# Scores from two float32r terms in 32-row tiles of the array, in place of three bf16 terms

**Profile.** One profiled execution on the slowest core, in us unless ns is written; L12 is line 12 of the kernel. 1 busy time (PEld: TensorE's weight loads), 2 busy tenths in 40 slices (PEclk: granted clock), 3 DMA queues, 4 the chain that ended last, 5 costly groups with the idle time before them and its releaser, 6 DMA issues.

```text
span 726.7 us, 13234 instructions
## 1 busy us (share of the span) xinstructions
PE 649.8 (89%) x3580; PEld 305.4 (42%) x3581; DVE 497.5 (68%) x875; ACT 414.8 (57%) x845; POOL 260.2 (36%) x405
## 2 busy tenths in 40 slices
PE   4468999999979999999899999599999999999894
PEld 2223332433323243333233323122488888888622
DVE  8967678778747867878998777367544444444375
ACT  1002776786746777677576677377644444444491
POOL 6331005105100610510436665773043444444440
PEclk9855999999989999999999999799999999999997
DMA  6451052150323225122024124210112212112193
GB/s 170 141 174 63 2 99 87 65 121 24 98 90 64 87 84 101 60 82 64 2 95 142 48 89 134 65 53 28 27 56 59 58 58 58 58 55 59 34 246 102
DMA packets 62852, 58.13 MB, mean 80 GB/s; under 512 B 6108, under 2 KB 58844, under 8 KB 61260
## 3 DMA queue, kind: packets, MB, share of 16 engines
q1 hardware_dynamic: 58488, 48.72, 24.1%
q0 software_dynamic: 4320, 8.89, 3.7%
HBM read 28.88 MB, written 28.32 MB: 79 GB/s over the span
## 4 chain that ended last, share of the span: by engine, by line
PE 68%; DVE 14%; POOL 6%; issue 6%; DMA 4%; ACT 2%; DVEq 0%; SPq 0%; ACTq 0%; POOLq 0%
PE ps L544 12%; PE ps L582 12%; PE ps L615 12%; PE ps L556 11%; PE ps L636 6%; DVE negm L903 6%; POOL slots L1217 5%; PE ps L496 3%; PE ps L625 3%; DVE x_sb L1048 3%; DMA k_st<-terms 2%; DVE xn L845 1%; PE ps L492 1%; PE ps L468 1%; PE ps L463 1%
## 5 line engine op out<-in xcount | busy, mean ns | idle before, releaser
L903 DVE TENSOR_REDUCE negm<-ps 128x2 f32<-128x1024 f32 x256 | 309.3, 1223 | 108.8 <-PE ps L556 106.8
L708 ACT ACTIVATE probs<-ps 128x512 f32<-128x512 f32 x512 | 297.7, 600 | 145.4 <-PE ps L544 130.2
L544 PE MATMUL ps<-q_st,k_st 102*128 102x512 bf16 x512 | 194.9, 388 | 4.0 <-ACT probs L708 1.4
L556 PE MATMUL ps<-k_st,q_st 96*128 96x512 bf16 x512 | 161.2, 398 | 7.1 <-DVE negm L903 6.6
L582 PE MATMUL ps<-probs,v_st 128*32 128x512 f32 x1024 | 138.1, 612 | 1.5 <-ACT ctx_sb L748 0.9
L544 PEld LDWEIGHTS ps<-q_st,k_st 102*128 102x128 bf16 x512 | 48.9, 97 | 157.2 <-ACT probs L708 108.7
L1239 POOL DMA_INDIRECT results<-v_stage,y_to x71 | 68.2, 961 | 111.2 <-DVE v_stage L1068 108.5
L1159 POOL CAST msplit<-negm 128x16 bf16<-128x16 f32 x32 | 6.9, 215 | 256.0 <-DVE negm L903 256.0
L615 PE MATMUL ps<-w_sb,xn 128*128 x284 | 97.5, 466 | 0.0
L1075 DVE TENSOR_TENSOR parts<-rest,ps 128x352 f32<-128x352 f32 x71 | 37.0, 521 | 79.9 <-PE ps L615 79.1
L770 ACT COPY parts<-ps 128x256 f32<-128x256 f32 x71 | 26.5, 373 | 87.4 <-PE ps L625 87.4
(11 more groups left out here) (154 smaller groups left out, 552.6 us busy)
## 6 DMA issues: line engine op xcount, KB each, us to landing
terms<-parts SPq DMA_DIRECT2D x16, 384.0 KB, 2.6
q_st<-terms SPq DMA_DIRECT2D x16, 384.0 KB
k_st<-terms SPq DMA_DIRECT2D x16, 384.0 KB
slots<-blank SPq DMA_DIRECT2D x12, 387.0 KB, 6.7
xt<-slots SPq DMA_DIRECT2D x71, 64.5 KB, 1.8
terms<-parts SPq DMA_DIRECT2D x16, 256.0 KB, 2.9
w_sb<-in_w SPq DMA_DIRECT2D x16, 176.0 KB
x_sb<-in_x SPq DMA_DIRECT2D x8, 256.0 KB, 4.9
```

The source lines that it names most:

```text
L544: nc.tensor.matmul(score_bank(b, s, j), k_st[par][0:ROWS + MROWS, place_of(h), kb * P:(kb + 1) * P], q_st[par][0:ROWS + MROWS, h // 2, :], ...
L556: last = nc.tensor.matmul(ps_m[:, qb, :], q_st[mb][0:ROWS, h // 2, qb * P:(qb + 1) * P], k_st[mb][0:ROWS, place_of(h), :], start=True, sto ...
L708: nc.scalar.activation(probs[:, n % 8, :], score_bank(b, s, j), ACT.Exp, scale=float(HD) ** -0.5).then_inc(probs_made, 1)
L903: nc.vector.tensor_reduce(negm[:, g % 2, 2 * half:2 * half + 2, kb], ps_m[:, 2 * half:2 * half + 2, :], axis=AX.X, op=ALU.max, negate=True ...
```

**Old kernel.**

| what | before |
|---|---|
| time, median of 3 runs (lowest to highest) | 725.54 us (725.32 to 731.26) |
| span of the profiled execution | 726.7 us |
| mean granted TensorE clock | 0.950 |
| PE busy | 649.8 us, 89% |
| PEld busy | 305.4 us, 42% |
| DVE busy | 497.5 us, 68% |
| ACT busy | 414.8 us, 57% |
| POOL busy | 260.2 us, 36% |
| chain that ended last | PE 68%, DVE 14%, POOL 6%, issue 6%, DMA 4%, ACT 2% |

**Task.**

```python
xn = _layernorm(x, axis=-1)
x = x + _L0_attn_ref(xn, W_Q, W_K, W_V, W_O) + _L0_ffn_ref(xn, Wg, W1, W2, W3)
...
q = q * cos + _rotate_half(q) * sin
k = k * cos + _rotate_half(k) * sin
scores = jnp.einsum('bhqd,bhkd->bhqk', q, k) / math.sqrt(HEAD_DIM)
attn = jax.nn.softmax(scores, axis=-1)
ctx = jnp.einsum('bhqk,bhkd->bhqd', attn, v)
...
h = jax.nn.silu(jnp.einsum('td,ehd->teh', xt, W1)) * jnp.einsum('td,ehd->teh', xt, W3)
out = jnp.einsum('teh,edh->ted', h, W2)
```

**Patch.** Queries and keys are split into two float32r terms. Three products are kept: 3 x 8 = 24 rows a head, and 2 rows for the maximum, 26 of the 32 rows of a tile of the array. The four heads of a group lie in the four row tiles of one stack. A matmul of scores or maxima reads the rows of its own head alone, so the zeros of the other head fall away. The maxima matmuls are made one query block of two heads at a time and are put between the scores one by one. The split takes three operations in place of five, the transposes of the maximum work on float32, the stacks are loaded by eight transfers a batch in place of four, and the results of the experts are loaded into other buffers at the end. The core of the diff:

```diff
@@ -40,12 +41,13 @@
 GROUPS = H // G
 STEPS = GROUPS * NT
 PAIRS = H // 2
-TERMS = 6
-ROWS = 2 * TERMS * HD
-MROWS = 2 * 3
-
-
-RUNS = [(0, 3, 0), (3, 2, 1), (5, 1, 2)]
+TERMS = 3
+ROWS = TERMS * HD
+MTERMS = 2
+ROW_TILE = P // 4
+
+
+RUNS = ([(0, 2, 0), (2, 1, 1)], [(0, 1, 0), (1, 1, 1), (2, 1, 0)])
 CHUNKS = -(-HID // P)
 LAST = HID - (CHUNKS - 1) * P
 
...
@@ -96,9 +98,9 @@
 IDENTITY = 3
 CONSTANTS = IDENTITY + 16
 
-def place_of(h):
-
-    return h % 2 * PAIRS + h // 2
+def rows_of(j, n):
+
+    return slice(ROW_TILE * j, ROW_TILE * j + n)
 
 
 ORDER = {}
...
@@ -152,13 +154,13 @@
         v_st = [sb(f"v_st{i}", [P, NT, H, 32]) for i in range(2)]
         rope_a, rope_b = sb("rope_a", [P, 2, L]), sb("rope_b", [P, 2, L])
         rest = sb("rest", [P, 2, L])
-        parts = sb("parts", [P, 2, 3, L], BF16)
-        q_st = [sb(f"q_st{i}", [P, PAIRS, L], BF16) for i in range(2)]
-        k_st = [sb(f"k_st{i}", [P, H, L], BF16) for i in range(2)]
+        parts = sb("parts", [P, 2, 2, L])
+        q_st = [sb(f"q_st{i}", [P, GROUPS, L]) for i in range(2)]
+        k_st = [sb(f"k_st{i}", [P, GROUPS, L]) for i in range(2)]
+        ones_row = sb("ones_row", [MTERMS, 1, L])
         negm = sb("negm", [P, 2, NT, G])
-        mrest = sb("mrest", [P, NT, G])
-        msplit = sb("msplit", [P, NT, G, 3], BF16)
-        mrow = sb("mrow", [G * 3, L], BF16)
+        msplit = sb("msplit", [P, NT, G, MTERMS])
+        mrow = sb("mrow", [G * MTERMS, L])
         probs = sb("probs", [P, 8, L])
         ctx_sb = sb("ctx_sb", [P, L])
         ctx_r = sb("ctx_r", [P, NT, G])
...
@@ -204,21 +206,22 @@
 
 
         as_tiles = "p k (t d) -> p (k t) d"
-        y_first = k_st[0][:].bitcast(F32).rearrange(as_tiles, d=D)
-        y_second = [q_st[0][:].bitcast(F32).rearrange(as_tiles, d=D)[:, i:i + 2 * NT] for i in (0, 2 * NT)] + [
+        y_first = rows[:, :, 0:D]
+        y_second = [v_st[0][:].rearrange("p k h c -> p (k h c)").rearrange("p (t d) -> p t d", d=D)[:, i:i + 2 * NT]
+                    for i in (0, 2 * NT)] + [
             a[:].rearrange(as_tiles, d=D) for a in (rope_a, rope_b)]
 
         slots = nc.dram_tensor("slots", (SLOT_TILES * P, ROW), F32).ap()
         results = nc.dram_tensor("results", ((2 * TILES + BLANKS) * P, D), F32).ap()
 
 
-        terms = nc.dram_tensor("terms", (2, 2, TERMS, HD * H, L), BF16).ap()
+        terms = nc.dram_tensor("terms", (2, 2, TERMS, HD * H, L), F32).ap()
 
 
         x_first, x_second, x_rest = sem("x_first"), sem("x_second"), sem("x_rest")
         w_loaded, ffn_w_loaded = sem("w_loaded"), sem("ffn_w_loaded")
         consts = sem("consts")
-        zeros_made, own_loaded = sem("zeros_made"), sem("own_loaded")
+        ones_made, ones_loaded = sem("ones_made"), sem("ones_loaded")
         rot_made = sem("rot_made")
         scores_made, probs_made = sem("scores_made"), sem("probs_made")
         pv_done, ctx_copied = sem("pv_done"), sem("ctx_copied")
...
@@ -330,17 +333,21 @@
                 sp.dma_start(dst, src).then_inc(w_loaded, 16)
             for b in range(1, B):
                 sp.dma_start(x_sb[:, NT * b:NT * (b + 1), :], x_dram[b]).then_inc(x_second if b < 3 else x_rest, 16)
+            sp.wait_ge(ones_made, 1)
             for i in (0, 1):
-                sp.dma_start(k_st[i][ROWS:ROWS + MROWS].bitcast(F32), own_head).then_inc(own_loaded, 16)
+                for j in range(G):
+                    first = ROW_TILE * j + ROWS
+                    sp.dma_start(k_st[i][first:first + MTERMS],
+                                 ones_row[:].to_broadcast([MTERMS, GROUPS, L])).then_inc(ones_loaded, 16)
 
             def write_parts(b, d):
 
                 if b >= 1:
-                    wait(sp, stacks_loaded, at(4 * 16 * b, 64, d))
+                    wait(sp, stacks_loaded, at(2 * G * 16 * b, 2 * G * 16, d))
                 for qk in (0, 1):
                     wait(sp, (q_split, k_split)[qk], at(b + 1, 1, d))
-                    for t, n, part in RUNS:
-                        src = parts[:, 0, 0:n, :] if qk == 0 else parts[:, 1, part:part + 1, :].to_broadcast([P, n, L])
+                    for t, n, part in RUNS[qk]:
+                        src = parts[:, qk, part:part + 1, :].to_broadcast([P, n, L])
                         sp.dma_start(terms[b % 2, qk, t:t + n].rearrange("t r l -> r t l"), src).then_inc(
                             (q_written, k_written)[qk], 16)
 
...
@@ -349,20 +356,17 @@
                 if b >= 2:
                     wait(sp, scores_made, at(4 * STEPS * (b - 1), 4 * STEPS, d))
                 for qk in (0, 1):
-                    wait(sp, (q_written, k_written)[qk], at(len(RUNS) * 16 * (b + 1), len(RUNS) * 16, d))
-                    for hh in (0, 1):
-                        rows_ = slice(hh * TERMS * HD, (hh + 1) * TERMS * HD)
-                        dst = q_st[b % 2][rows_] if qk == 0 else k_st[b % 2][rows_, hh * PAIRS:(hh + 1) * PAIRS]
+                    wait(sp, (q_written, k_written)[qk], at(16 * len(RUNS[qk]) * (b + 1), 16 * len(RUNS[qk]), d))
+                    for j in range(G):
+                        dst = (q_st, k_st)[qk][b % 2][rows_of(j, ROWS)]
                         sp.dma_start(dst.rearrange("r p l -> r (p l)"), terms[b % 2, qk].rearrange(
-                            "t (two d p) l -> two t d (p l)", two=2, d=HD)[hh]).then_inc(stacks_loaded, 16)
+                            "t (j d p) l -> j t d (p l)", j=G, d=HD)[j]).then_inc(stacks_loaded, 16)
 
             def step(b, s, d):
 
                 if s == 0 and -1 <= b < B - 1 and b != 0:
                     write_parts(b + 1, d)
                 if s == 2 and -1 <= b < B - 1 and b != 0:
-                    if b == -1:
-                        sp.wait_ge(zeros_made, 2)
                     load_stacks(b + 1, d)
                 if (b, s) == (-1, 4):
                     write_parts(1, 0)
...
@@ -382,9 +386,10 @@
                         grp, n = GROUPS * b + u[3], use_no(b, "maxT", u[3], d)
                         wait(sp, misc_emptied, n + 1)
                         pb = (b + u[3] // GROUPS) % 2
-                        for pr in range(G // 2):
-                            sp.dma_start(q_st[pb][ROWS:ROWS + MROWS, 2 * (u[3] % GROUPS) + pr, :],
-                                         mrow[MROWS * pr:MROWS * (pr + 1), :]).then_inc(max_rows, 16)
+                        for j in range(G):
+                            first = ROW_TILE * j + ROWS
+                            sp.dma_start(q_st[pb][first:first + MTERMS, u[3] % GROUPS, :],
+                                         mrow[MTERMS * j:MTERMS * (j + 1), :]).then_inc(max_rows, 16)
 
                 if (b, s) == (B - 1, EXPERTS_AT + 1):
                     load_results(range(0, B // 4))
...
@@ -458,10 +463,9 @@
                     pe.wait_ge(misc_emptied, n)
                 if kind == "maxT":
                     pe.wait_ge(max_split, at(GROUPS * b + rel + 1, GROUPS, d))
-                    dst = misc.bitcast(BF16)
                     for qb in range(NT):
-                        last = nc.tensor.transpose(dst[0:3 * G, qb * P:(qb + 1) * P],
-                                                   msplit[:, qb].rearrange("p g t -> p (g t)"), ident_bf[:])
+                        last = nc.tensor.transpose(misc[0:MTERMS * G, qb * P:(qb + 1) * P],
+                                                   msplit[:, qb].rearrange("p g t -> p (g t)"), ident[:])
                 elif kind == "ctxT":
                     pe.wait_ge(ctx_copied, at(GROUPS * b + rel + 1, GROUPS, d))
                     for qb in range(NT):
...
@@ -540,32 +544,37 @@
                         pe.wait_ge(probs_made, n - 3)
                     elif n >= 2:
                         pe.wait_ge(probs_made, at(n - 1, 4 * STEPS, d))
-                    h = G * g + j
-                    nc.tensor.matmul(score_bank(b, s, j), k_st[par][0:ROWS + MROWS, place_of(h), kb * P:(kb + 1) * P],
-                                     q_st[par][0:ROWS + MROWS, h // 2, :],
+                    own = rows_of(j, ROWS + MTERMS)
+                    nc.tensor.matmul(score_bank(b, s, j), k_st[par][own, g, kb * P:(kb + 1) * P].bitcast(F32R),
+                                     q_st[par][own, g, :].bitcast(F32R),
                                      start=True, stop=True).then_inc(scores_made, 1)
 
-                def maxima(half):
+                def maxima(half, hh):
+
                     if not find:
                         return
-                    h = G * mg + kb
+                    pr, qb = divmod(2 * kb + half, NT)
                     m = 2 * (NT * grp + kb) + half
-                    if m >= 2:
+                    if m >= 2 and hh == 1:
                         pe.wait_ge(max_found, at(m - 1, 2 * STEPS, d))
-                    for qb in (2 * half, 2 * half + 1):
-                        last = nc.tensor.matmul(ps_m[:, qb, :], q_st[mb][0:ROWS, h // 2, qb * P:(qb + 1) * P],
```

(76 more changed lines are left out.)

**Estimate beforehand.** TensorE was taken to set the pace before, VectorE and ScalarE after the change. 725.5 us less 45 (attention) less 3 (start) plus 7 (weight loads, transposes, draining) gave about 685 us, range 660 to 745.

**Outcome.** The kernel now needs 11.9% more time.

| what | before | after |
|---|---|---|
| time, median of 4 runs each (lowest to highest) | 727.53 us (725.32 to 731.26) | 817.62 us (810.82 to 831.64) |
| ratio, 95% interval | | 1.119, 1.115 to 1.124 |
| span of the profiled execution | 726.7 us | 829.9 us |
| mean granted TensorE clock in it | 0.950 | 0.762 |
| PE busy | 649.8 us, 89% | 716.3 us, 86% |

The change is slower by 12%. The profiled execution was the longest of the four (831.64 us, and it lies outside the ratio); the other three ran at clocks of 0.784 to 0.795.

What follows compares the result with a forecast made beforehand.

Steps and rivals of the forecast that it cites:

- at the full clock: Attention stage: TensorE, busy 49.82 of 52.00 us at the full clock, sets the pace; a batch is some 59 us.
- overlap two by two: Attention step: neighbouring row tiles overlap, so eight matmuls take about 1.0 us, not 1.72; TensorE some 45 us a batch.
- the strongest way to slower: Attention: extra float32r passes or half clock add some 0.2 us a step, near 750 us; slower by over 1%: 0.27.
- 53 us a batch in place of 59: Attention: VectorE (46 us) and ScalarE (42) bound a batch; with mutual waits 53 us, saving 45 us over some 7.5 batches.
- a few waits between the engines: Attention: what the three engines wait for each other, included in the 53 us a batch.
- one pass: Attention's score and maxima matmuls: each takes one pass in float32r; more than one was part of the way to slower.
- the 3 us foreseen: Start of the kernel: a memset of 1.78 us and VectorE steps of 0.69 us leave the chain, saving 3 us.
- The 7 us set down: Estimated cost of float32 weight loads, transposes of the maxima and draining between tile shapes, priced by no row: 7 us.

**Why the prediction was wrong.**

**Outcome.** 685 us, or at worst 745, was forecast, and 817.6 us measured against 727.5: 12% slower in place of 6% faster. Two causes make the difference. First and larger, with matmuls that read 24 to 26 of the array's 128 rows TensorE was granted half the clock through much of the attention stage: the mean clock of the run fell from 0.95 to 0.79. Second, loads of 24 rows in three outer pieces move 80 GB/s where those of 48 rows in six moved 136, and small transfers behind them come too late. Put alone into the old kernel, the first (bf16 matmuls reading 26 and 24 rows) took 981 us, the second (each load split in two) 764.6 us.

**The step that failed: "at the full clock".** What failed is the assumption that TensorE keeps its clock. The forecast let the eight matmuls of a step (four scores, four maxima) overlap two by two in about 1.0 us and so took TensorE's work down to some 45 us a batch, at the full clock that the old trace showed. The low clock was named as the strongest way to slower, since the array would be "a quarter filled", but was priced at 0.2 us a step and 750 us, and given too small a chance. It is dearer than that, as it slows all that TensorE does: the product with v took 1.86 us at half clock where it took 1.00, four transposes of the context 1.05 where the old kernel had 0.44 at the full clock. In the chain a plain step went from 3.1 us at the full clock to 4.6 at half.

**At the full clock the gain was smaller as well.** VectorE and ScalarE were to set the pace at 53 us a batch in place of 59, 6 us less. With the loads mended, one batch of 16 steps was seen wholly at the full clock: it took 56.9 us, and the batch at the same place of the old kernel 59.4, so 2.5 us were gained. Under half of the forecast gain is there even at the full clock. A plain step took 3.10 us in the change, against 3.05 us in the old kernel, though its eight matmuls took less time. The chain passes from TensorE to the round trip of score and exponential through two banks, a round trip that was put at a few waits between the engines. This is read from the chain; no run tried more banks.

**What loses the clock.** It is the rows in use, in float32r and in bf16 alike. With every score and maxima matmul reading all 128 rows, in float32r and with nothing overlapping, the clock was 0.947; with every one of them reading the same 24 or 26 rows it was 0.628, while TensorE was busy 99.59 of 100 us; in the old kernel with bf16 matmuls of 26 and 24 rows it was 0.64. In the trace of the change a wait comes first: after 4.16 us of it the clock was 0.50 from 238 to 268 us, under the narrow matmuls and with the engine busy again, and it was full from 270 us on, with two matmuls of a projection that read 128 rows in between. From 270 to 298 us the narrow matmuls then ran at the full clock, until the next wait. The old kernel, with 102 and 96 rows, was back at the full clock by 216 us, after a wait of 5.23 us that ended at 209.72 us. Two added matmuls of 128 rows a step took the clock from 0.79 to 0.906. Where between 26 and 96 rows the change comes was not tried.

**The term that was missing: the loads.** The stacks are now loaded by eight transfers a batch in place of four, of half the rows each, and the forecast has no term for it. The old trace shows a DMA share of 0.38 in the loading, six of 16 engines, and with the new loads it is 0.19, three. That follows the count of terms, the outermost size on the DRAM side: 6, then 3. "DMA: Bandwidth & Descriptors" of the Trainium skill gives the rule in the section on why a DMA increments its semaphore by 16: the number of engines is the largest up to 16 that divides the slowest dimension of both sides. Six divides 6 and 48 rows, three divides 3 and 24, and both traces agree. With eight outer pieces the share was 0.50 (eight of 16) at 166 GB/s, the first load took 7.68 us in place of 18.04, and the whole kernel 777.0 us in place of 817.6.

**How it reached the end.** The loads are off the chain after the first. But the rows of the maximum, 4 KB each, are issued behind them and TensorE cannot start a group of heads without them. None of the longest pieces of the old chain is a wait for them; after, the chain has four, of 6.7 to 14.0 us, 36.8 us in sum. When the loads alone were split in the old kernel, six such waits came up (57.3 us) and the kernel lost 38 us; when the loads of the change got eight outer pieces, the waits were gone.

**What was right.** Row tiles do overlap, and by about as much as was assumed: at the full clock two scores and two maxima in four different tiles took 0.44 us, where four one after another took 0.86. Where two of the four fell into the tile of the other two, they took 0.67 us. A plain step has one set of each kind, 1.11 us for the eight matmuls, against the 1.0 us of the forecast. Float32r goes through in one pass, every 0.23 us for 512 columns when nothing overlaps. The memset of 1.78 us and two steps of each split left the start, but the first load, slower by 5.2 us there, took back more than the 3 us foreseen.

**What stays open.** With the added full-row matmuls and the better loads together the kernel takes 751.4 us, 25 above before. With the added matmuls a batch at the full clock takes 62.5 us and without them 56.9. Over some 7.5 batches that is an estimated 42 us, so the 25 us need no third cause. The change at the full clock without them would come out near 710 us by this estimate; no run shows it. The 7 us set down for float32 weight loads, transposes and draining stand in no run by themselves. A weight load of the scores took 193 ns in float32r with all 128 rows, and 97 ns in the old kernel.

**What to carry to other kernels.**

A matmul packed into few rows of the array saves rows, not time, unless neighbours overlap. It can also cost the clock for everything else on TensorE, so ask of each stretch how many rows of the array its matmuls read, not only how busy the engine is. Where tiles are to overlap, order the matmuls so that neighbours lie in different tiles: four took 0.44 us so, and 0.67 us where tiles were shared. Before splitting a transfer, or changing what its outermost dimension counts, read the DMA share during it, as the same bytes in three outer pieces moved at 80 GB/s, in six at 136 and in eight at 166. A transfer off the critical path still decides when small ones issued behind it land.

**What the hardware showed that was not expected.**

- TensorE busy 99.59 of 100 us at a granted clock of 0.50, with 24 to 26 rows in use; with 128 rows in use the mean over the run was 0.947.
- Work added to the engine that bounds the kernel made it faster: two more matmuls of 128 rows a step took the change from 817.6 to 801.1 us, and with the better loads from 777.0 to 751.4 us.
- The issue of a transfer by ScalarE costs it 571 ns each. Moving 128 small transfers there took the kernel from 817.6 to 899.6 us, and the clock from 0.79 to 0.71, though the wait for them fell to 1% of the chain.
